# A decoder layer in float32 on one core: value banks, load order, grouped scores and the engine that issues the channel exchange

## The edit

- Tiles: the values get four PSUM banks instead of two (the cross products share them later). ACT adds the bias of tile n+3 before it copies the values of tile n. GpSimd, not ACT, issues the two DMAs that exchange neighbouring channels. Values go to DRAM with 17 columns a head, one DMA a tile instead of two. Most inputs are loaded between tiles, by their use, and the first group's q and k too.
- First maxima: ACT sums the sizes of the weights among the tiles; the totals are formed before the maxima, and the six rounding steps run between them. The first max rows are turned after half of the maxima and stored from the first block.
- Attention: a step forms its four scores in a row, into two pairs of banks, and one exponential takes a pair (128x1024). Four buffers of exponentials instead of two. A maximum reads one bank (128x512), with three banks for maxima instead of two pairs of banks.

The diff, cut to its core; UNITS becomes 32 a group and MAXIMA is 64:

```diff
@@ -201,27 +218,42 @@
...
+            def cross_inputs():
+                load(ctxT[:], by_chunk(t["ctxT"], CK), small_in)
+                load(wk[:], by_chunk(t["wk"], CK), small_in)
+                load(wv[:], by_chunk(t["wv"], CK), small_in)
+            def projection_inputs():
+                load(u["projT"][:], by_chunk(t["projT"]), projection_in)
+                load(u["proj_b"][:], t["proj_b"].partition_broadcast(P), projection_in)
+                for c in range(CC):
+                    load(v_column[:, c:c + 1], t["v_b"][c * P:(c + 1) * P].unsqueeze(1), projection_in)
+                load(u["ident"][:], t["ident"], projection_in)
+            def later_inputs(n):
+                if n == 0:
+                    load(xT[1][:], by_chunk(t["xT"][1]), x_in[1])
+                if n == 4:
+                    load(w_raw[:, 0].rearrange("p (c n) -> p c n", c=CC), by_chunk(t["w1T"]), ffn_in)
+                if n == 5:
+                    load(w_raw[:, 1].rearrange("p (c n) -> p c n", c=FT), by_chunk(t["w2T"]), ffn_in)
+                if n == 9:
+                    projection_inputs()
+                if n == 11:
+                    cross_inputs()
+                if n == 13:
+                    load(wqT[:], by_chunk(t["wqT"]), products_in)
+                if n == 14:
+                    load(wo[:], by_chunk(t["wo"]), products_in)
...
+                sp.dma_start(t["v_rows"][b, 2 * m:2 * m + 2].rearrange("e p x -> p e x"),
+                             v_ext[:, n % 2].rearrange("p e h x -> p e (h x)")).then_inc(v_out[n % 2], 16)
...
@@ -236,12 +268,18 @@
...
-                    load_qk(sp, t, u["q0"], u["k0"], 0, 0, group_in)
+                if 6 <= n < 6 + PARTS:
+                    load_qk(sp, t, u["q0"], u["k0"], 0, 0, group_in, (n - 6,))
+                later_inputs(n)
...
             for st in range(2 * HG):
...
+                if st == ROWS_AT:
+                    sp.wait_ge(turned, 3)
+                    store_max_rows(sp, u["q0"], max_rows_t, 0, rows_out)
...
@@ -277,12 +316,12 @@
...
-                if n >= 2:
-                    pe.wait_ge(v_ext_done, n - 1)
+                if n >= 4:
+                    pe.wait_ge(v_ext_done, n - 3)
...
-                        mm = nc.tensor.matmul(v_ps[:, n % 2, e], x[:, c, tok:tok + P],
+                        mm = nc.tensor.matmul(v_ps[:, n % 4, e], x[:, c, tok:tok + P],
...
@@ -303,10 +342,25 @@
             def free_bank(r):
-                if r < 2:
-                    pe.wait_ge(v_ext_done, TILES)
+                if r == 0:
+                    pe.wait_ge(v_ext_done, TILES - 2)
+                elif r == 1:
+                    pe.wait_ge(quant, 1)
+                    pe.wait_ge(bias_added, 1)
...
+            def weight_totals():
+                pe.wait_ge(v_ext_done, TILES)
+                pe.wait_ge(ones_done, 2)
+                pe.wait_ge(abs_done, 2)
+                nc.tensor.matmul(v_ps[:, 2, 0, 0:2], ones[:], abs_sum[:], start=True, stop=True).then_inc(total_done, 1)
+                pe.wait_ge(projection_in, 80)
+                for c in range(CC):
+                    mm = nc.tensor.matmul(v_ps[:, 3, 0], v_column[:, c:c + 1].to_broadcast([P, P]), u["projT"][:, c],
+                                          start=(c == 0), stop=(c == CC - 1))
+                mm.then_inc(bias_done, 1)
...
@@ -377,10 +423,6 @@
...
-                act.wait_ge(plain_done, n + 1)
-                act.dma_start(swapped[0:P:2, m], plain[1:P:2, m]).then_inc(swap_in[m], 16)
-                act.dma_start(swapped[1:P:2, m], plain[0:P:2, m]).then_inc(swap_in[m], 16)
...
@@ -396,9 +438,17 @@
...
-                    act.wait_ge(v_out[n % 2], 32 * (n // 2))
+                    act.wait_ge(v_out[n % 2], 16 * (n // 2))
...
-                               v_ps[:, n % 2].rearrange("p e (h d) -> p e h d", d=D)).then_inc(v_ext_done, 1)
+                               v_ps[:, n % 4].rearrange("p e (h d) -> p e h d", d=D)).then_inc(v_ext_done, 1)
+            def sum_weights(n):
+                if n == 0:
+                    act.wait_ge(ffn_in, 32)
+                else:
+                    act.wait_ge(abs_done, 1)
+                nc.scalar.activation(sizes[:], w_raw[:, n], ACT.Abs, accum_out=abs_sum[:, n:n + 1]).then_inc(abs_done, 1)
...
@@ -431,10 +481,12 @@
                 add_bias(n)
             for n in range(TILES):
                 first_part(n)
+                if n + 3 < TILES:
+                    add_bias(n + 3)
                 take_values(n)
                 second_part(n)
-                if n + 3 < TILES:
-                    add_bias(n + 3)
+                if n in (10, 12):
+                    sum_weights(n // 2 - 5)
             for c in range(KV):
                 take_keys_and_values(c)
             act.wait_ge(rot_done, TILES)
...
@@ -449,6 +501,13 @@
...
+            for n in range(TILES):
+                m = n % 4
+                if n >= 4:
+                    pool.wait_ge(rot_done, n - 3)
+                pool.wait_ge(plain_done, n + 1)
+                pool.dma_start(swapped[0:P:2, m], plain[1:P:2, m]).then_inc(swap_in[m], 16)
+                pool.dma_start(swapped[1:P:2, m], plain[0:P:2, m]).then_inc(swap_in[m], 16)
...
@@ -498,30 +557,41 @@
...
+            def turn_rows():
+                dve.wait_ge(neg_done, 1)
+                nc.vector.tensor_copy(parts_max[:, 0:16], u["neg_max"][:, 0]).then_inc(turned, 1)
+                dve.wait_ge(turned, 1)
+                nc.vector.tensor_tensor(parts_max[:, 16:32], u["neg_max"][:, 0], parts_max[:, 0:16],
+                                        ALU.subtract).then_inc(turned, 1)
+                dve.wait_ge(turned, 2)
+                nc.vector.transpose(max_rows_t[:], parts_max[:]).then_inc(turned, 1)
+            def weight_scales():
...
+                nc.vector.tensor_scalar(dequant[:], v_ps[:, 2, 0, 0:2], 1.0 / (C * F), 1e-5, ALU.mult,
...
+                dve.wait_ge(bias_done, 1)
+                nc.vector.tensor_tensor(u["proj_b"][:], v_ps[:, 3, 0], u["proj_b"][:], ALU.add).then_inc(bias_added, 1)
...
+            def scale_weights(n):
...
+                nc.vector.tensor_scalar(w_raw[:, n], w_raw[:, n], w_scale[:, n:n + 1], MAGIC, ALU.mult,
+                                        ALU.add).then_inc(rounded, 1)
+            def cap_weights(n):
+                dve.wait_ge(rounded, n + 1)
+                nc.vector.tensor_scalar(w_raw[:, n], w_raw[:, n], MAGIC, 1.0, ALU.subtract, ALU.min).then_inc(rounded, 1)
+            def floor_weights(n):
+                dve.wait_ge(rounded, n + 3)
+                dst = (w1q, w2q)[n]
+                nc.vector.tensor_scalar(dst[:].rearrange("p c n -> p (c n)"), w_raw[:, n], -1.0, None,
+                                        ALU.max).then_inc(rounded, 1)
+            between = {2: (scale_weights, 0), 5: (scale_weights, 1), 8: (cap_weights, 0), 11: (cap_weights, 1),
+                       20: (floor_weights, 0), 23: (floor_weights, 1)}
...
@@ -532,14 +602,14 @@
...
-            dve.wait_ge(ffn_in, 32)
-            for n in range(2):
-                sum_weights(n)
+            weight_scales()
...
-            round_weights()
-            dve.wait_ge(bias_done, 1)
-            nc.vector.tensor_tensor(u["proj_b"][:], for_max[:, 0, 1, 0:C], u["proj_b"][:], ALU.add).then_inc(bias_added, 1)
+                if n in between:
+                    step, which = between[n]
+                    step(which)
+                if n == 15:
+                    turn_rows()
...
@@ -560,18 +630,19 @@
...
-        v = [sb(f"v{n}", [P, KT, HG, VW], F32) for n in range(2)]
-        probs = sb("probs", [P, 2, HG, HALF], F32)
+        v = [sb(f"v{n}", [P, KT * HG * (D + 1) + VW - D - 1], F32) for n in range(2)]
+        probs = sb("probs", [P, 4, HG, HALF], F32)
...
-        scores = ps("scores", [P, 3, HALF])
-        for_max = ps("for_max", [P, 2, 2, HALF])
+        scores = ps("scores", [P, 2, 2, HALF])
+        for_max = ps("for_max", [P, 3, HALF])
...
+        v_end_done = sem("v_end_done")
...
@@ -710,24 +774,35 @@
...
-                pe.wait_ge(max_taken, PAIRS * (NG * b + gl - 1) + n + 1)
+                first = 1 if (gl, n) == (0, 0) else 0
+                pe.wait_ge(max_taken, MAXIMA * (NG * b + gl - 1) + 2 * n - 1 + first + 2)
...
-                    mm = nc.tensor.matmul(for_max[:, n % 2, odd], q[gl][rows, half, h, tile * P:(tile + 1) * P],
+                    mm = nc.tensor.matmul(for_max[:, (MAXIMA * gl + 2 * n + odd) % 3],
+                                          q[gl][rows, half, h, tile * P:(tile + 1) * P],
...
-                mm.then_inc(max_scores, 1)
-            def form_scores(b, gl, w):
-                half, tile, h = w // 32, w // 4 % 8, w % 4
-                if w % 32 == 0:
+                    mm.then_inc(max_scores, 1)
+            def form_scores(b, gl, step):
+                half, tile = step // 8, step % 8
+                if step % 8 == 0:
...
```

(137 more changed lines are left out.)

60 lines of the change are left out of this document (17 added, 43 removed).

## What the kernel has to compute

```python
qkv = x @ qkv_w.T + qkv_b                        # B 4, L 1024, C 256
q, k, v = heads(qkv)                             # H 16, D 16
q = q * cos + x_rot(q) * sin                     # x_rot: (-x[odd], x[even]), neighbouring channels exchanged
k = k * cos + x_rot(k) * sin
attn = softmax(q @ k.T * D ** -0.5)
x = layernorm(x + (attn @ v) @ proj_w.T + proj_b)
...
x = layernorm(x + cross_attention(x, ctx_768))   # 77 context tokens, 16 heads of 64
x = layernorm(x + ffn(x))                        # weights rounded to -1, 0, 1, scale = mean of their sizes
```

## Baseline

| | before |
|---|---|
| time, median of 3 runs | 1734.05 us (1732.83 to 1734.27) |
| profiled execution | 1735.08 us, its span 1733.3 us |
| PE busy | 1397.1 us (81%) |
| DVE busy | 1279.1 us (74%) |
| ACT busy | 933.7 us (54%) |
| POOL (GpSimd) busy | 382.5 us (22%) |
| mean granted TensorE clock | 0.899 of full speed |
| 480 maxima of the second block (L793, DVE) | 565.7 us busy, 1220 ns each, 96.3 us idle before them |
| 1024 exponentials (L851, ACT) | 530.5 us busy, 605 ns each, 180.0 us idle before them |
| first block (tiles, then maxima and cross products) | 0 to about 274 us |
| second block | to about 1014 us; its last exponential ends at 1009 us |

### Profiler output for the unedited kernel

One profiled execution on the slowest core, in us unless ns is written; L12 is line 12 of the kernel. 1 busy time (PEld: TensorE's weight loads), 2 busy tenths in 40 slices (PEclk: granted clock), 3 DMA queues, 4 the chain that ended last, 5 costly groups with the idle time before them and its releaser, 6 DMA issues. The chain is left out here.

```text
span 1733.3 us, 23049 instructions
## 1 busy us (share of the span) xinstructions
PE 1397.1 (81%) x6745; PEld 614.7 (35%) x6758; DVE 1279.1 (74%) x1707; ACT 933.7 (54%) x1512; POOL 382.5 (22%) x343
## 2 busy tenths in 40 slices
PE   6665786999899998999999967988767786867623
PEld 3333431222122221222222235655555554645402
DVE  3454567888788887888888435779877977887566
ACT  2333254777677776777767831237514751663270
POOL 0000000000000000000010023436474546446355
PEclk8878798999899999999999989998889888988756
DMA  9556553322112222222210240040013001000000
GB/s 300 194 158 201 188 190 101 79 56 54 45 41 55 56 55 58 57 56 57 56 51 24 56 123 15 1 131 1 1 57 100 0 0 58 25 1 1 25 0 25
DMA packets 111040, 119.28 MB, mean 69 GB/s; under 512 B 17544, under 2 KB 89672, under 8 KB 110408
## 3 DMA queue, kind: packets, MB, share of 16 engines
q1 hardware_dynamic: 108360, 109.42, 21.8%
q10 hardware_dynamic: 2560, 8.39, 1.3%
HBM read 69.13 MB, written 39.98 MB: 63 GB/s over the span
## 5 line engine op out<-in xcount | busy, mean ns | idle before, releaser
L793 DVE TENSOR_REDUCE halves<-self_for_max 128x2 f32<-128x1024 f32 x480 | 565.7, 1220 | 96.3 <-PE self_for_max L717 96.3
L851 ACT ACTIVATE self_probs<-self_scores 128x512 f32<-128x512 f32 x1024 | 530.5, 605 | 180.0 <-PE self_scores L729 176.4
L743 PE MATMUL self_acc<-self_probs,self_v 128*32 128x512 f32 x2048 | 277.1, 613 | 0.9 <-ACT self_probs L851 0.7
L1095 PE MATMUL tok_y_ps<-tok_vo,tok_pT 128*128 128x256 f32 (+1 forms) x640 | 168.4, 425 | 31.3 <-DVE tok_rp L1369 29.5
L729 PE MATMUL self_scores<-self_q,self_k 112*128 112x512 bf16 x512 | 158.9, 386 | 6.5 <-ACT self_probs L851 4.0
L1095 PEld LDWEIGHTS tok_y_ps<-tok_vo,tok_pT 128*128 128x128 f32 (+1 forms) x640 | 136.9, 217 | 64.6 <-DVE tok_rp L1369 25.7
L1051 PE MATMUL tok_s_ps<-tok_qk,tok_rT 128*128 128x462 f32 (+1 forms) x384 | 142.2, 521 | 5.4 <-DVE tok_e L1393 3.3
L779 POOL TENSOR_TENSOR x<-x,proj_b 128x2048 f32<-128x2048 f32 x1 | 4.5, 4526 | 614.1 <-DMA x<-in_x 614.1
L1211 ACT COPY tok_pT<-tok_t_ps 128x512 f32<-128x512 f32 (+1 forms) x96 | 46.3, 514 | 149.9 <-PE tok_t_ps L1080 148.9
L1080 PE MATMUL tok_t_ps<-ident,tok_e 128*128 128x128 f32 x320 | 57.6, 324 | 81.9 <-POOL tok_e L1297 53.5
L729 PE MATMUL self_scores<-q,k 112*128 112x512 bf16 x256 | 83.2, 402 | 24.1 <-DMA q<-self_max_rows_t 13.8
(11 more groups left out here) (161 smaller groups left out, 1978.4 us busy)
## 6 DMA issues: line engine op xcount, KB each, us to landing
parts<-qkv_part SPq DMA_DIRECT2D x48, 256.0 KB, 2.5
qkv_swapped<-qkv_plain ACTq DMA_DIRECT2D x32, 256.0 KB, 2.4
values<-qkv_v_ext SPq DMA_DIRECT2D x32, 256.0 KB, 3.4
self_v<-values SPq DMA_DIRECT2D x16, 512.0 KB, 4.9
self_q<-parts SPq DMA_DIRECT2D x96, 64.0 KB, 2.7
self_k<-parts SPq DMA_DIRECT2D x96, 64.0 KB, 2.4
cross_qk<-qkv_plain SPq DMA_DIRECT2D x8, 616.0 KB, 3.3
cross_rows<-qkv_swapped SPq DMA_DIRECT2D x8, 616.0 KB
```

The lines of the kernel that those rows point to most:

```text
L743: mm = nc.tensor.matmul(acc[VW * h:VW * (h + 1)], v[gl % 2][:, tile, h], probs[:, step % 2, h], start=(tile == 0), stop=(tile == 7), tile_ ...
L793: nc.vector.tensor_reduce(halves[:, half, first:first + 5:4, keys], for_max[:, n % 2], AX.X, ALU.max).then_inc(max_taken, 1)
L851: nc.scalar.activation(probs[:, step % 2, h], scores[:, (UNITS * gl + w) % 3], ACT.Exp, scale=float(D) ** -0.5).then_inc(exp_done, 1)
L1095: mm = nc.tensor.matmul(y_ps[:], pT[rows, k % 2, j], vo[rows, j], start=(j == 0), stop=(j == JT - 1))
```

## Expected

Tiles bounded by PE at 7.7 us each, VectorE's five operations of 1.22 us and transfers (39 MB, 135 us at 290 GB/s); attention steps by VectorE. Gains 50 + 22 + 27 = 99 us, hence 1635 us, range 1602 to 1675.

## Timing with the edit

Faster: a run takes 2.8% less time than it did.

| | before | changed |
|---|---|---|
| time, median | 1733.51 us (1732.83 to 1734.27) | 1685.3 us (1674.98 to 1690.69), 4 runs |
| ratio to before | | 0.9715 [0.9665, 0.9764] |
| profiled execution, its span | 1735.08, 1733.3 us | 1682.38, 1680.6 us |

The account below looks back on a forecast made before the run.

Parts of the forecast that it names:

- the second: Between last first maximum and attention's first: rounding between the maxima, sums to ScalarE, max rows out early; 22 us gained.
- The tile stage: Sixteen tiles, 200 us: four value banks and bias ahead of the copy cut PE's waits; end near 150 us, 50 us gained.
- Attention: Attention steps of 2.72 us: maxima in four pieces, PE without waits between single scores; 0.1 us less in 256 steps, 27 us.
- The rival to the other side: Attention: three single banks bring PE's pair 0.35 us late twice a step; step 3.4 us, 1836 us; chance of slower 0.05.
- The exchange on GpSimd: Tiles: GpSimd's issue of the exchange runs two tiles ahead of the rotation and should not show; no size given.

## Review

### Why the prediction was wrong in size

The prediction had the sign and named what helped, but its gain was twice the measured one: 99 us forecast, 48 us measured (1733.5 to 1685.3 us), outside its range of 1602 to 1675 us. The sum was 50 us for the tiles, 22 us for the first maxima and the hand-over to attention, and 27 us for attention. By the two profiled executions, 52.7 us apart, these three were 39.2 us, a loss of 7.1 us, and 19.1 us; the rest gave 1.5 us. The step that failed is the second: it counted work taken off VectorE and put at nothing what the change does to the chain of the cross products.

**What made the kernel faster.** Two things in the main. First, four PSUM banks for the values: PE no longer waits until ScalarE has emptied one of two. With two banks and ScalarE's old order, all else as changed, the kernel took 1707.7 us, 22 us more, and PE waited 2.62 us in each tile again; with four banks and the old order it took 1681.5 us, so it is the banks and not the order. Second, attention: its stretch from first to last exponential fell from 727.6 to 708.5 us. Before, PE had no time left there (99.3% busy from 500 to 600 us) and VectorE waited 0.36 us a step for it; with four scores in a row, in pairs of banks, PE's step is 0.11 us shorter and VectorE runs through its maxima without a gap. With the scores one at a time again the kernel took 1774.9 us, 90 us more, some 10 of them ahead of attention. That run put back the order, the single banks and the narrow exponentials together, and no run has grouped scores with the old maxima of two banks, so how the 19.1 us divide is not shown.

Of the tile stage's 39.2 us the banks are 19.6 us: with two of them the last split ended at 176.1 us instead of 156.5 us. The other half was not isolated. The traces point to the issue of the exchange: in the loop through two banks PE waited 3.99 us a tile before, when ScalarE issued it, and 2.62 us with two banks and GpSimd issuing, and the difference of 1.37 us is close to what ScalarE spent on issuing (1.25 to 1.34 us); over the stage these waits were 56.3 and 40.5 us. With four banks that loop is gone, and giving the issue back to ScalarE changed nothing (1687.4 us). That it counted with two banks was not tried.

**The tile stage: near by luck, as two errors met.** It was said that tiles would end near 150 us from 200 us, limited by PE at 7.7 us a tile or by 39 MB at 290 GB/s. They ended at 156.5 us, from 195.7 us. But none of the named limits set this end. PE's 7.7 us was a figure of a stalling PE: kept busy, at a granted clock of 1.00 (15 to 30.6 us), a tile took 5.16 us. And PE then stood 32 us idle for three loads of x, in the profile's waits 22.7 and 9.2 us. The transfers kept the DMA engines 0.38, 0.77 and 0.87 busy in the three stretches of 50 us. The change issues the second x behind the stores of the first tile, at 36.3 us, when PE had been ready for it since 30.6 us; the third and fourth were behind the fourth tile's stores before too, which a slow PE did not feel (3.9 us). The loads by use were put at nothing. With only the x loads earlier the kernel took 1657.9 us, 27 us less, and the tiles ended at 128.6 us; with all inputs ahead of the tiles, 1655.4 us, 30 us less. PE's work was put too long and its waits for x too short, and only so the forecast of the stage came near.

**The stage of first maxima and cross products: the largest error.** It was said that the gap between the last of the first maxima and attention's first, 21.2 us and taken as 22, would go whole, because the rounding, the sums and the max rows leave it. It fell to 12.5 us. By ScalarE's instructions the hand-over gave 8.8 us, as the six rounding steps no longer stand in it: from the last copy of cross products to the first exponential 15.1 us before, 6.3 us after. The stage before it grew by 15.9 us, 70.4 to 86.3 us, so that the two together lost 7.1 us: an error of 29 us. The forecast looked at VectorE's work only, and what sets this stage is the chain PE, ScalarE, DMA of the cross products. By ScalarE's copies the 16 us are: 4.0 us more until the first copy, which waits for the parts of the last tiles to land (12.6 us, before 8.6 us); 4.7 us more in the keys and values (24.3 us), whose matmuls ran at a granted clock of 0.50, the lower level, from 168 to 182 us, after PE had been idle 21.3 us and again 6.2 us; 6.0 us more in the query products; 1.3 us more in the rest. The 4.7 us are not a steady figure: in the kernel with the scores one at a time, whose first block is the same, the clock stayed at 0.50 until 201 us and the keys and values took 32.2 us. For the query products the queue of SyncE shows the cause:

```profile
193.35 9.67 SPq L285 DMA_DIRECT2D cross_qk<-qkv_plain  x5
207.79 2.73 SPq L89 DMA_DIRECT2D q<-qkv_max_rows_t  x4
210.57 5.10 SPq L285 DMA_DIRECT2D cross_qk<-qkv_plain  x3
```

SyncE holds back the sixth store of query products until the first max rows are turned (207.8 us) and stored, and ScalarE waits 6.6 us for a buffer. That this is worth 6 us was read in the trace and not tried by itself. That the loads with the last tiles cost this stage time is shown: with all inputs ahead of the tiles, the wait for the parts was 6.9 us, the keys and values took 17.7 us, and the whole stretch from the last split to the first exponential took 80.2 us, against 92.6 us in the changed kernel and 85.5 us before. So 12.4 of the 29 us are put down to the loads by use.

**Attention: step length right, its sum too large.** It was said that 2.72 us would become about 2.62 us, pieces of 128x512 costing 0.61 to 0.68 us, and PE losing its waits between single scores. The pieces cost 0.66 us (ten in 6.60 us), the step 2.61 us. PE had no such waits from 500 to 600 us; what shrank is its own sequence: two pairs of scores held it 0.54 us each before (563.12 to 563.66 us), four in a row 0.97 us (561.77 to 562.74 us), 0.11 us less. But 256 steps of 0.1 us, which are 26 and not the 27 us of the forecast, are not the gain. At the end of each half of a group VectorE combines and turns the maxima, 0.87 us here, and part of that fell into its idleness before, while none is left now:

```profile
546.80 0.19 DVE L871 TENSOR_REDUCE neg_max<-halves 128x16 f32<-128x32 f32 x1
547.02 0.17 DVE L878 CAST self_parts_max<-neg_max 128x16 bf16<-128x16 f32 x1
547.23 0.18 DVE L880 TENSOR_TENSOR self_parts_max<-neg_max,self_parts_max 128x16 bf16<-128x16 f32 x1
547.54 0.21 DVE L885 STREAM_TRANSPOSE self_max_rows_t<-self_parts_max 128x32 bf16<-128x32 bf16 x1
547.67 12.88 DVE L866 TENSOR_REDUCE halves<-self_for_max 128x1 f32<-128x512 f32 x20
```

A half of a group, eight steps and one such combining, lasted 22.11 us before (540.35 to 562.46 us) and 21.60 us after (526.07 to 547.67 us), 0.5 us less where eight times 0.11 is 0.9. Over 240 steps the starts of the maxima span 671.9 us against 686.1 us, 14 us less, where 240 x 0.11 is 26 us; the last group, which forms no maxima, gave 5 us more (from last maximum to last exponential 36.2 to 31.3 us).

The Trainium skill, in Perfetto Trace Analysis, section Optimizing Scalar/DVE Operations, puts the overhead of a VectorE instruction on PSUM at about 125 ns of busy time. This case agrees: 1.18 us for a piece of 1024 (two in 2.36 us) and 0.66 us for one of 512 differ by one overhead of 2 x 0.66 - 1.18 = 0.14 us.

**The rival to the other side: real, but behind a condition.** It was said that three single banks might bring PE's pair late twice a step, 0.35 us each, and make a step 3.4 us. With the scores one at a time a lateness of this kind is what the trace shows, though once a step and of 0.55 us: VectorE idles so long ahead of its four pieces, PE's second pair of maxima waits 0.25 us for a bank, a step takes 3.03 us, and the kernel is slower than before by 2.1%. Four scores in a row remove it: PE reaches each pair of maxima while VectorE still has a piece to do, and VectorE shows no gap.

**The exchange on GpSimd: said not to show, and with four banks it did not.** 1687.4 us with ScalarE, 1685.3 us with GpSimd. GpSimd spends 0.54 us on each issue, and the exchange lands after 3.2 us (median) instead of 2.4 us, both hidden, as the rotation comes two tiles later. The Trainium skill, in Trainium Kernel Development and Optimization, section Key Constraints, says that DMAs of SyncE's, ScalarE's and GpSimd's queues run on the same 16 engines, and that issuing from several only saves the sequencer's issue time. By that the most to gain was ScalarE's issue time; the two times above agree that with four banks it is worth nothing.

### What to carry to other kernels

When a stalled engine is freed, ask first what it will want next and who issues that: a load that stood in a queue behind stores was early enough for a PE at 11 to 12 us a tile and 11 us late for one at 5.2 us. A load "by use" must be placed by the time of its use on the new schedule, and its place in an in-order queue counts with all that the queue waits for ahead of it.
For a stage that several engines share, list the chain that ended last there, before crediting work taken off another engine; and when a step loses its idle time, add back the small work that used to hide in it.

### What was not expected of the hardware

- The granted clock fell after PE's idle stretches, and the first work behind them was slow: the eight q and k matmuls of a tile took 3.60 us in a row of tiles and 5.67 to 6.72 us right after a wait for x of 9 to 12 us. After the first of these waits the granted clock was 0.64 (41.7 to 47.3 us), and 1.00 in the row of tiles behind it (49 to 64 us); read as the levels 1.2 and 2.4 GHz, these are matmuls partly at the lower one. A wait of 11.05 us thus cost 13.1 us.
- PE's waits also made its own work look longer than it is: value matmuls of 128x256, which came right behind its waits, took 621 ns before, and 379 ns in the changed kernel, where they wait for nothing. So a forecast from the busy times of a stalling PE was half too high (7.7 against 5.16 us a tile).
